# Last expert layer of a four-layer gated cross-attention decoder: the expert slots ordered by round, set and expert, and two tiles laid out anew

**Profile.** One profiled execution on the slowest core, in us unless ns is written; L12 is line 12 of the kernel. 1 busy time (PEld: TensorE's weight loads), 2 busy tenths in 40 slices (PEclk: granted clock), 3 DMA queues, 4 the chain that ended last, 5 costly groups with the idle time before them and its releaser, 6 DMA issues.

```text
span 712.6 us, 14703 instructions
## 1 busy us (share of the span) xinstructions
PE 608.8 (85%) x5691; PEld 404.1 (57%) x5691; DVE 445.8 (63%) x1250; ACT 320.9 (45%) x706; POOL 212.0 (30%) x412
## 2 busy tenths in 40 slices
PE   4999999999996898456897799899987878856887
PEld 4666667666654695324563555445555655534775
DVE  4476778878786116779888766366576567146442
ACT  2445453536333352746333123136576677612453
POOL 2124343363545256500214225312524211020000
PEclk9999999999998899777799999999999899856999
DMA  9780000000002252000001511030030300030001
GB/s 289 176 262 1 1 1 1 1 16 1 8 9 79 70 157 78 1 0 0 1 1 36 121 51 54 11 109 6 13 95 6 99 9 6 4 120 0 3 3 60
DMA packets 33751, 34.94 MB, mean 49 GB/s; under 512 B 8746, under 2 KB 29522, under 8 KB 33106
## 3 DMA queue, kind: packets, MB, share of 16 engines
q1 hardware_dynamic: 31216, 31.41, 15.2%
q0 software_dynamic: 1024, 2.11, 0.9%
q10 hardware_dynamic: 1442, 0.48, 0.3%
HBM read 20.02 MB, written 5.26 MB: 35 GB/s over the span
## 4 chain that ended last, share of the span: by engine, by line
PE 66%; DVE 15%; issue 6%; ACT 6%; POOL 4%; DMA 2%; POOLq 0%; DVEq 0%; ACTq 0%; SPq 0%
PE bank L2007 5%; PE bank L594 5%; PE bank L1716 5%; PE bank L518 4%; PE bank L2022 4%; PE bank L550 4%; PE bank L527 4%; PE bank L447 3%; PE bank L1775 3%; PE bank L2055 3%; POOL y_tokens L1234 2%; PE bank L537 2%; PE bank L562 2%; PE bank L2457 2%; PE bank L1290 2%
## 5 line engine op out<-in xcount | busy, mean ns | idle before, releaser
L2158 DVE TENSOR_REDUCE mx<-bank 128x4 f32<-128x512 f32 (+1 forms) x128 | 72.0, 582 | 44.5 <-PE bank L2015 43.3
L2226 ACT ACTIVATE area_a<-bank 128x512 f32<-128x512 f32 (+1 forms) x128 | 74.0, 596 | 45.2 <-PE bank L2022 43.8
L949 ACT ACTIVATE area_a<-bank,beta 128x154 f32<-128x154 f32 x128 | 41.9, 411 | 74.3 <-PE bank L518 74.1
L1037 POOL TENSOR_TENSOR area_a<-area_a,rs 128x512 f32<-128x512 f32 (+1 forms) x48 | 40.8, 878 | 50.5 <-DVE rs L753 50.5
L594 PEld LDWEIGHTS bank<-area_a 128*128 128x128 f32 x320 | 39.5, 191 | 18.4 <-ACT area_a L942 9.7
L447 PE MATMUL bank<-ones_b 128*128 128x512 bf16 x154 | 48.0, 409 | 1.7 <-DVE X L1875 0.9
L594 PE MATMUL bank<-area_a 128*128 128x128 f32 x320 | 46.4, 285 | 0.0
L518 PE MATMUL bank<-ctx_flat,area_a 128*128 128x154 f32 x256 | 42.1, 299 | 0.0
L550 PE MATMUL bank<-area_a,xnT 128*128 128x512 f32 (+1 forms) x96 | 41.7, 515 | 0.0
L518 PEld LDWEIGHTS bank<-ctx_flat,area_a 128*128 128x128 f32 x256 | 36.9, 192 | 7.9 <-issue 7.3
L1716 PE MATMUL bank<-area_a 128*128 128x512 f32 x80 | 39.5, 622 | 0.0
(11 more groups left out here) (359 smaller groups left out, 1486.2 us busy)
## 6 DMA issues: line engine op xcount, KB each, us to landing
area_a<-xn_area SPq DMA_DIRECT2D x48, 128.0 KB, 2.5
area_b<-in_w SPq DMA_DIRECT2D x16, 256.0 KB
f<-in_f SPq DMA_DIRECT2D x1, 2048.0 KB
area_a<-in_f SPq DMA_DIRECT2D x1, 2048.0 KB, 8.1
area_b<-xn_area SPq DMA_DIRECT2D x6, 308.0 KB, 5.5
area_a<-in_rows SPq DMA_DIRECT2D x10, 128.0 KB, 2.7
x_slots<-xn_area SPq DMA_DIRECT2D x1, 1032.0 KB, 7.4
area_a<-x_slots SPq DMA_DIRECT2D x8, 129.0 KB
```

The lines of the kernel that those rows point to most:

```text
L949: m = act.activation(kk0[:, g % 2, h, :], src[:, (h - lo) * 2 * T:(h - lo + 1) * 2 * T], ACT.Identity, bias=beta0[:, h:h + 1])
L1037: pool.tensor_tensor(e, e, rs0[:, b % 2, lo:hi].unsqueeze(2).to_broadcast([128, hi - lo, SLOTS0[c][1] - SLOTS0[c][0]]), ALU.mult).then_inc ...
L2158: dve.tensor_reduce(mx3[:, b % 2, aux, heads3(half, 1 - odd)], SCORES_RING3[j % 2][:, 0:4 * n].rearrange("p (h k) -> p h k", k=n), AX.X, A ...
L2226: act.activation((ea3 if aux else em3)[:, heads3(half, odd), :], EXP_RING3[j % 2][0:T if aux else 128, :].rearrange("p (h q) -> p h q", q= ...
```

**Old kernel.**

- median of three timed runs: 716.92 us
- the profiled execution's own time: 714.47 us
- span of that execution: 712.6 us
- PE busy in the span: 608.8 us (85%)
- DVE busy: 445.8 us (63%)
- ACT busy: 320.9 us (45%)
- DMA, mean over the span: 49 GB/s
- mean granted TensorE clock: 0.929

**Reference program.**

```python
def _L3_ffn_ref(x, controller, f1, bias, f2):          # x: layernorm of x, B=16, L=128, d=128
    t = controller.shape[1]                            # 32 experts, and 32 tokens in a group
    grouped = x.reshape(B, L // t, t, d)
    logits = jnp.einsum('bgtd,des->bgtes', grouped, controller)      # e: 32 experts, s: 4 sets
    logits = logits + tie                              # linspace(0, 1e-6) over t
    perm = (logits == jnp.max(logits, axis=-3, keepdims=True)).astype(x.dtype)
    dispatched = jnp.einsum('bgtd,bgtes->bgesd', grouped, perm)
    inner = jax.nn.relu(jnp.einsum('bgesd,desf->bgesf', dispatched, f1) + bias)   # f: 32
    intermediate = jnp.einsum('bgesf,esfd->bgesd', inner, f2)
    out = jnp.einsum('bgesd,bgtes->bgtd', intermediate, perm)
    return out.reshape(B, L, d)
x = x + jnp.tanh(g_ffn[3]) * _L3_ffn_ref(_layernorm(x), ...)
```

**Change tried.** The slots are numbered anew: instead of 4 e + s (expert e, set s), a slot is 8 (4 r + s) + e mod 8, where r = e div 8 is the round. The host permutes the columns of `f1_3` and `ctrl3` accordingly (`by_round`), so `perm3` and `pt3` follow. `d3` becomes [128 slots][64 groups] and `out3` becomes [64 groups][128 slots]; groups are held in the order g, r, j.

- The gathering matmuls write `D_BANK[r][:, j::4]`: 128 columns, 16 bytes apart in PSUM. The copies to `d3` read the bank in order and write 128 runs of 4 floats.
- `first` reads 64 adjacent floats of `d3`.
- `second` writes `F_BANK[r][s_][:, e % 8::8]`: 64 columns, 32 bytes apart. The copies to `out3` read the bank in order and write 64 runs of 8 floats.
- `rows` reads 128 adjacent floats of `out3`.

The number of instructions, their order, their waits, the sizes of operands and the DMAs are the same.

```diff
-        d3 = carve("A", (at4, (NG3, ES3)), 128)
+        d3 = carve("A", (at4, (ES3, NG3)), 128)
-        out3 = carve("B", (at5, (ES3, NG3)), 128)
+        out3 = carve("B", (at5, (NG3, ES3)), 128)
...
-                        m = pe.matmul(D_BANK[r][:, j * 128:(j + 1) * 128], xn4[p, g % 2, j, :], pt3[p, g % 2, j, :], start=True, stop=True)
+                        m = pe.matmul(D_BANK[r][:, j::4], xn4[p, g % 2, j, :], pt3[p, g % 2, j, :], start=True, stop=True)
...
-                        m = pe.matmul(IN_BANK[r][F3 * s_:F3 * s_ + F3, (e % 8) * NG3:(e % 8 + 1) * NG3], f1_3[:, SETS3 * e + s_, :],
-                                      d3[:, :, SETS3 * e + s_], start=True, stop=True)
+                        es = 8 * (SETS3 * r + s_) + e % 8
+                        m = pe.matmul(IN_BANK[r][F3 * s_:F3 * s_ + F3, (e % 8) * NG3:(e % 8 + 1) * NG3], f1_3[:, es, :],
+                                      d3[:, es, :], start=True, stop=True)
...
-                        m = pe.matmul(F_BANK[r][s_][:, (e % 8) * NG3:(e % 8 + 1) * NG3], f2_3[p, e, :], in3[p, e, :], start=True, stop=True)
+                        m = pe.matmul(F_BANK[r][s_][:, e % 8::8], f2_3[p, e, :], in3[p, e, :], start=True, stop=True)
...
-                    m = pe.transpose(ROWS_BANK[b % 2][:, r * 128:(r + 1) * 128], out3[:, :, 4 * b + r], ident[:, :])
+                    m = pe.transpose(ROWS_BANK[b % 2][:, r * 128:(r + 1) * 128], out3[:, 16 * (b // 4) + 4 * r + b % 4, :], ident[:, :])
...
-            return d3[:, 16 * g + r:16 * g + 13 + r:4, :]
+            return d3[:, :, 16 * g + 4 * r:16 * g + 4 * r + 4]
...
-            return out3[:, 8 * SETS3 * r + s_:8 * SETS3 * (r + 1):SETS3, :]
+            return out3[:, :, 8 * (SETS3 * r + s_):8 * (SETS3 * r + s_ + 1)]
...
-                    dve.tensor_copy(d3_view(g, r), D_BANK[r][:, :].rearrange("p (j e) -> p j e", e=ES3)).then_inc(d3_dve_done, 1)
+                    dve.tensor_copy(d3_view(g, r), D_BANK[r][:, :].rearrange("p (e j) -> p e j", j=4)).then_inc(d3_dve_done, 1)
...
-                    dve.tensor_copy(out3_view(r, s_), F_BANK[r][s_][:, :].rearrange("p (e g) -> p e g", g=NG3)).then_inc(out3_dve_done, 1)
+                    dve.tensor_copy(out3_view(r, s_), F_BANK[r][s_][:, :].rearrange("p (g e) -> p g e", e=8)).then_inc(out3_dve_done, 1)
...
+    def by_round(w):
+        w = w.reshape(D, 4, E3 // 4, SETS3, -1)
+        return w.transpose(0, 1, 3, 2, 4)
...
-        "f1_3": a["L3_ffn_f1"].reshape(D, ES3, F3),
+        "f1_3": by_round(a["L3_ffn_f1"]).reshape(D, ES3, F3),
-        "ctrl3": a["L3_ffn_controller"].reshape(D, ES3),
+        "ctrl3": by_round(a["L3_ffn_controller"]).reshape(D, ES3),
```

More of the change, by code:

```diff
@@ L2535, in scalar_moe3 @@
                 for r in (0, 1):
-                    act.activation(d3_view(g, r), D_BANK[r][:, :].rearrange("p (j e) -> p j e", e=ES3), ACT.Copy).then_inc(d3_act_done, 1)
+                    act.activation(d3_view(g, r), D_BANK[r][:, :].rearrange("p (e j) -> p e j", j=4), ACT.Copy).then_inc(d3_act_done, 1)
                 if g < 2:
@@ L2546, in leave @@
                 for s_ in (0, 1):
-                    act.activation(out3_view(r, s_), F_BANK[r][s_][:, :].rearrange("p (e g) -> p e g", g=NG3), ACT.Copy).then_inc(out3_act_done, 1)
+                    act.activation(out3_view(r, s_), F_BANK[r][s_][:, :].rearrange("p (g e) -> p g e", e=8), ACT.Copy).then_inc(out3_act_done, 1)
             relu(0)
```

**Outcome.** New time over old: 0.9877, so faster.

The changed kernel took 707.22 us (median of 4 runs, 704.44 to 709.47) against 716.58 of the kernel before (715.88 to 719.48): a ratio of 0.9877, 95% interval 0.9838 to 0.9916. That is 9.4 us less, where 9.9 were forecast. In later runs beside the experiments it had a median of 709.06 us (12 runs, 704.86 to 716.36) against 717.9 (17 runs, 711.75 to 734.35): 0.9898, interval 0.9858 to 0.9938. Some executions of either kernel are over 1.5% longer, at a lower mean clock; ratios and intervals leave them out, medians and ranges do not. The profiled execution took 705.82 us, 8.65 less than that of before.

The account below looks back on a forecast made before the run. PE was taken to set the pace of the products and row steps. Gains of 5.9 us (first) and 4.0 (rows), all else nothing, sum to 9.9: from a median of 716.92 to 707.0 us, forecast's own range 704 to 709.

Parts of the forecast that it names:

- first, 5.9 us: In the two products, first reading one run takes 23 ns a record, with copies at 1.29 us; gain 5.9 us.
- rows, 4.0 us: In the row steps, each transpose reading one run saves 63 ns, 0.25 us a step over 16 steps; gain 4.0 us.
- ACT loop of 0.82: In the row steps, the loop through ACT's copy, 0.82 us a step, sets the most that rows can gain, 5.0 us.
- Strided PSUM writes, nothing: In second and the gathering, writing PSUM at a stride costs PE nothing; upper bound 16.1 us.
- rivals of 723.1 and 711.0: Strided PSUM writes in second and the gathering cost 16.1 us in full (chance 0.09), or 4.0 shared by four banks (0.08).
- Short runs, nothing: Copies to d3 and out3 writing short runs cost nothing; rival: doubled copies, 6.3 us more, 713.3 us, chance 0.05.
- Slow copies: Rival: leave(0) and leave(1) copies beside first stay at 3.5 and 2.3 us; 710.2 us, chance 0.13.
- The clock: Rival: granted clock stays low in all row steps, costing 8.5 to 12.8 us; 717.6 us in the middle, chance 0.06.

Follow-up runs that it names:

- the other order: Changed kernel with first(3) issued before second(1) and second(3) before second(2), biases, relus and copies following; 709.15 us the first time, 708.93 us the second.
- copies permute: Changed kernel, but PE writes PSUM in one run and the DVE and ACT copies read the banks at a stride; 711.40 us in a single execution.
- line 447 in one run: Changed kernel with each bf16 matmul of line 447 (results unused) cut to 256 columns, written in one run; 700.66 us in a single execution.
- out3 part alone: Kernel before with out3 laid out anew and the new slot order; d3 stays [groups][slots], read by first at stride 512 bytes; 708.55 us, ratio 0.9866.
- one strided load: Changed kernel, but the first of four row transposes in each step reads its stationary at stride 256 bytes; 708.77 us in a single execution.

**Why the prediction was right.**

*The time and the sign*: 707.0 forecast, 707.22 measured. The sum of 9.9 was 9.2 in the profiled pair. It is nearer than its terms: the products gave 0.5 us more and the rows 1.3 less than forecast, and that the two offset each other in part is luck.

*first, 5.9 us*: measured 6.4. I had 15.4 us from first to the rows, and it was 14.9. The term's size was off in the record, 14 ns and not 23: the row that I took it from has 128 moving columns, this one 64. It moved the sum by only 0.5 us, since the schedule that I had written out already ended on the copies of leave(0), with no slack; what PE saved beyond that became its waits of 0.57, 0.47 and 0.46 us.

*Why the copies were slow*: I had said that PE's strided read and the copies hinder each other. That it was PE's read is shown by the pad in d3 alone. That it was the stride as such is wrong: stride 512 with the new numbering leaves the copies at 1.29. What I costed as an edit at nothing, the numbering of the slots, brings 4.6 of the 6.4 us when it comes alone. The forecast of the copies was right although I had not seen that; whether reading in one run would have freed them with the old numbering, as I reasoned, no run shows.

*rows, 4.0 us*: measured 2.7, the term that was mis-sized. The weight load fell as I said, 254 to 141 ns. But the spacing went from 180 to (0.66 - 0.27) / 3 = 129 ns (0.66 is the length of a step's set in the timeline), where I took 117 from a set of eight elsewhere: 51 ns a transpose, 0.19 us a step and not 0.25. The step that failed is that comparison. In every such set the first spacing is the longest, 168 ns and then 109 in the set of eight (its starts in the trace of before), so it counts for one in seven there and for one in three in a step. Place by place the difference is 82 ns once and about 38 for the others. At the low clock the steps gained still less, which takes the 3.0 us of 16 steps to 2.7. The ACT loop of 0.82 was not reached.

*Strided PSUM writes, nothing*: right, and the reason given is borne out: at a stride of 8 bytes a bank still took 256 columns in 0.216 us, 1.2 a ns, above the 0.6 of second and the 1.1 of the gathering. Their own strides, 32 and 16 bytes, were not run at the bf16 rate. The rivals of 723.1 and 711.0 fell.

*Short runs, nothing*: right; copies with runs of 4 and of 8 take what they took. Before, the pair of copies to d3 was, in the timeline:

```profile
665.46 1.29 DVE L2505 COPY area_a<-bank 128x512 f32<-128x512 f32 x2 [1.58 <-PE bank L2416]
```

*Slow copies*: fell. *The clock*: in the form that I gave it, low in all row steps, it didn't come. "Recovered within 2.5 us" was a misreading of a window that lay inside the low stretch: before, the clock was low for 3.4 us, and so it was after. In a smaller form the rival did come: the clock fell before the first row transpose in four of the nine profiled executions in which first reads one run (the changed kernel and the other order the second time, copies permute, line 447 in one run), and in none of the five in which it doesn't. That PE's waits are the cause is not shown; the other five had such waits too. In the run with the out3 part alone all 16 row steps ran at full clock, 15.73, with products at 16.65. That isn't owed to the layout as far as is known: the slot order alone had the same products, 16.69, and a clock of 0.50 for 3.4 us in the row steps. The sum, 32.4, is 0.5 above the changed kernel's best and 2.1 below its other execution. Whether reading d3 in one run is worth anything in the whole time, beside the new slot order, is therefore not shown by these runs: 708.55 against 707.22 and 709.06.

**What to carry to other kernels.**

Where several matmuls run side by side on quarters of the array, try another placement of their moving streams relative to each other before laying tiles out anew: here a permutation of the slots on the host alone gave 4.6 of the 6.4 us in the products, and a pad of one float in d3 nearly as much (products 17.2 against 16.7). A float32 result was written to PSUM 16 and 32 bytes apart without cost at 28 or 29 ns a record, so that a permutation can ride on the matmul; for bf16 operands and 256 columns 8 bytes apart it doubled the time. And a term taken from a neighbour's row should match its column count and the length of its set: mine were 23 ns for 14 and 63 ns for 51, and only the schedule, written out to the next wait, kept the first from mattering.

**What the runs showed of the hardware.**

- Four float32 matmuls on four 32-column tiles, 64 moving columns each, whole length over count: 16 ns a record with the operand in one run (a spacing of 14), 29 at stride 512 with streams 32 bytes apart, 31 at stride 516 and 4 bytes apart, 42 at stride 512 and 4 bytes apart; in the last case DVE's copy beside it took up to 2.8 us in place of 0.69, and PE 53 ns. A bias add on DVE beside the same matmuls took 0.69; why that one was spared stays open.
- At a granted clock of 0.50 two rounds of first in one run took 3.64 us in place of 1.99 (other order, the second time); at stride 516 they took 4.00 at 0.50 and 4.03 at 1.00 (both tiles padded, d3 padded alone).
- A weight load of 128 x 128 float32 has 141 ns in one run, 220 at stride 260 bytes and 254 at stride 256.
- A bf16 matmul with 256 columns, written 8 bytes apart, takes as long as one with 512 in one run: a spacing of 0.216 us.
- PE stopped without a wait, for up to 0.97 us, in seven profiled executions with first in one run, each time after the 38th or 39th record of a round (of second, and once of first). In both executions with two clear stops in the original order (copies permute, one strided load) these lie 127 or 128 records apart. Instructions are loaded by DMA in this stretch (four loads of 16 KB in 15 us), and after each clear stop the next such load began 1.2 to 1.7 us after PE went on. So the stops lie at a fixed place between two loads; that PE waits for instructions I haven't shown.
